# Two grouped-query attentions as one stream of heads each, with another rounding order in the first layer's feed-forward mean and another exponential shift

### Which function is being tuned?

```python
def L1_attn(x, Wq, Wk, Wv, Wo):                     # self-attention
    q, k, v = heads(x @ Wq), heads(x @ Wk), heads(x @ Wv)
    q = q * cos + rotate_half(q) * cos
    k = k * cos + rotate_half(k) * cos
    p = softmax(q @ k.T * HD ** -0.5)               # each k, v serves 4 query heads
    return (p @ v) @ Wo

def L2_xattn(h, enc, mask, Wq, bq, Wk, bk, Wv, bv, Wo, qn_w, kn_w):
    q, k, v = heads(h @ Wq + bq), heads(enc @ Wk + bk), heads(enc @ Wv + bv)
    q, k = rmsnorm(q, qn_w), rmsnorm(k, kn_w)       # over the head width
    p = softmax(q @ k.T * HD ** -0.5 + mask)
    return (p @ v) @ Wo
```

### What does the change do?

The loop over groups goes in both attentions. Keys and values of all four heads are projected first, then 64 units run in one stream, and the queries of a head are projected between the units of the heads before it, into a ring of three. In the cross-attention the keys lie with tokens on partitions, are normalised there and turned; the mean of a query's squares comes out of a product with a single column of ones, its inverse root is taken by GpSimd and is multiplied into the scores together with the mask; the value and key biases are added by VectorE. The last four heads' results lie in the room of keys and values that are no longer read. The next stage's weights are asked for after the stage's own groups, no longer before. In the first layer, the query projection takes its two halves of the width in the other order, the shift is -6.375 in place of -6.5, and the feed-forward's mean is the sum that ScalarE accumulates beside GELU. New code (lines without a minus are added, with the old ones where they are short):

```diff
-    SHIFTS = (-6.5, -6.375)
+    SHIFTS = (-6.375, -6.375)
...
-                    for c in (1, 0):
+                    for c in range(DC):
                         mm = pe.matmul(bank[n % 4][:, :], self.wq[:, i, c, :],
                                        core.x_T[:, c, half * HALF:(half + 1) * HALF],
-                                       start=(c == 1), stop=(c == 0))
+                                       start=(c == 0), stop=(c == DC - 1))
...
-                    dve.tensor_scalar(factor, moments[:, :, 0], -1.0, None, ALU.mult).then_inc(d.sem, 1)
+                    dve.tensor_scalar(factor, self.h_sum, -1.0 / self.F, None, ALU.mult).then_inc(d.sem, 1)
...
-                    act.activation(hidden[:, t, :], hidden[:, t, :], ACT.Gelu).then_inc(a.sem, 1)
+                    act.activation(hidden[:, t, :], hidden[:, t, :], ACT.Gelu,
+                                   accum_out=self.h_sum[:, t:t + 1]).then_inc(a.sem, 1)
...
 class L1Attention, run:
+        def q_item(pe, h, half):
+            n = 2 * h + half
+            if half == 0 and h % self.R == 0:
+                pe.wait_ge(q_turned, h // self.R + 1)
+            if n >= 2:
+                pe.wait_ge(q_copied, n - 1)
+            else:
+                pe.wait_ge(k_copied, 2 * self.HKV)
+            w = self.turned[h // self.R % 2]
+            r = h % self.R
+            for c in range(DC):
+                mm = pe.matmul(bank[half][:, :], w[:, c, r * P:(r + 1) * P],
+                               core.x_T[:, c, half * HALF:(half + 1) * HALF], start=(c == 0), stop=(c == DC - 1))
+            mm.then_inc(q_ready, 1)
...
+                sp.wait_ge(kv_turned, 1)
+                self.group_load(core, sp, 1)
+                for i in range(2, self.HKV):
+
+                    sp.wait_ge(q_turned, i - 1)
+                    self.group_load(core, sp, i)
                 load_next(sp)
...
+                pe.wait_ge(self.kv_loaded, 32)
+                for n in range(NT):
+                    if n >= 2:
+                        pe.wait_ge(v_copied, n - 1)
+                    for c in range(DC):
+                        mm = pe.matmul(bank[2 + n % 2][:, :], core.x_T[:, c, n * P:(n + 1) * P], self.wv[:, c, :],
+                                       start=(c == 0), stop=(c == DC - 1))
+                    mm.then_inc(v_ready, 1)
+                    g, half = divmod(n, 2)
+                    if n == 0:
+                        pe.wait_ge(kv_turned, 1)
+                    if n >= 2:
+                        pe.wait_ge(k_copied, n - 1)
+                    for c in range(DC):
+                        mm = pe.matmul(bank[half][:, :], turned_wk[:, c, g * P:(g + 1) * P],
+                                       core.x_T[:, c, half * HALF:(half + 1) * HALF],
+                                       start=(c == 0), stop=(c == DC - 1))
+                    mm.then_inc(k_ready, 1)
+                for half in range(2):
+                    q_item(pe, 0, half)
+                pe.wait_ge(v_copied, NT)
+                for s in range(self.UNITS + attn.VALUES_LAG):
+                    h, b = divmod(s, B)
+                    if s < self.UNITS:
+                        if b == 0:
+                            pe.wait_ge(q_copied, 2 * (h + 1))
+                        attn.scores(pe, base, s, [(q_T[:, h % self.Q_RING, b * S:(b + 1) * S],
+                                                   k_T[:, h // self.R, b * S:(b + 1) * S])])
+                    u = s - attn.VALUES_LAG
+                    if 0 <= u < self.UNITS:
+                        attn.values_T(pe, base, u,
+                                      lambda kt: v[:, u // B // self.R, u % B * QT + kt, :])
+                    if 0 <= s - attn.TURN_LAG < self.UNITS:
+                        attn.turn(pe, base, s - attn.TURN_LAG)
+                    if b % 2 == 0 and h + 1 < self.H:
+                        q_item(pe, h + 1, b // 2)
...
+                def rotate_queries(h, half):
+                    dve.wait_ge(q_ready, 2 * h + half + 1)
+                    dst = q_T[:, h % self.Q_RING, half * HALF:(half + 1) * HALF].rearrange("p (b s) -> p b s", b=2)
+                    dve.scalar_tensor_tensor(dst, bank[half][:, :].rearrange("p (b s) -> p b s", b=2),
+                                             self.HD ** -0.5, cos, ALU.mult, ALU.mult).then_inc(q_copied, 1)
+                for n in range(2 * self.HKV):
+                    g, half = divmod(n, 2)
+                    dve.wait_ge(k_ready, n + 1)
+                    dst = k_T[:, g, half * HALF:(half + 1) * HALF].rearrange("p (b s) -> p b s", b=2)
+                    dve.tensor_tensor(dst, bank[half][:, :].rearrange("p (b s) -> p b s", b=2), cos,
+                                      ALU.mult).then_inc(k_copied, 1)
+                for half in range(2):
+                    rotate_queries(0, half)
+                for s in range(self.UNITS + attn.OUT_LAG):
+                    h, b = divmod(s, B)
+                    if s < self.UNITS:
+                        attn.row_max(dve, base, s)
+                    if 0 <= s - 1 < self.UNITS:
+                        attn.normalise(dve, base, s - 1)
+                    if b % 2 == 0 and h + 1 < self.H:
+                        rotate_queries(h + 1, b // 2)
+                    u = s - attn.OUT_LAG
+                    if 0 <= u < self.UNITS:
+                        b = u % B
+                        attn.copy_values_T(dve, base, u, attended_T[u // B][:, b * S:(b + 1) * S])
...
 class L2Cross, run:
+                def k_tile(n):
+                    if n >= 4:
+                        pe.wait_ge(k_biased, n - 3)
+                    for c in range(DC):
+                        mm = pe.matmul(bank[n % 4][:, :], core.ctx_T[:, c, n * P:(n + 1) * P], self.wk[:, c, :],
+                                       start=(c == 0), stop=(c == DC - 1))
+                    mm.then_inc(k_ready, 1)
+                def v_tile(n):
+                    if n >= 4:
+                        pe.wait_ge(v_copied, n - 3)
+                    for c in range(DC):
+                        mm = pe.matmul(bank[4 + n % 4][:, :], core.ctx_T[:, c, n * P:(n + 1) * P], self.wv[:, c, :],
+                                       start=(c == 0), stop=(c == DC - 1))
+                    mm.then_inc(v_ready, 1)
+                def turn_keys(n):
+                    pe.wait_ge(k_scaled, n + 1)
+                    if n >= 4:
+                        pe.wait_ge(k_placed, n - 3)
+                    elif n >= 2:
+                        pe.wait_ge(v_copied, 5 + n)
+                    for g in range(self.HKV):
+                        mm = pe.transpose(bank[TURNED_AT[n % 4]][:, g * P:(g + 1) * P],
+                                          k_tok[:, n, g * P:(g + 1) * P], core.ident[:, :])
+                    mm.then_inc(k_turned, 1)
+                def q_item(h, half):
+                    if half == 0 and h % self.R == 0:
+                        i = h // self.R
+                        pe.wait_ge(self.q_loaded[i % 2], 16 * (i // 2 + 1))
+                    if h >= 1:
+                        pe.wait_ge(q_copied, 2 * h + half - 1)
+                        if half == 1:
+                            pe.wait_ge(eps_added, h)
+                    else:
+                        pe.wait_ge(k_biased, NT)
+                    r = h % self.R
+                    for c in range(DC):
+                        mm = pe.matmul(bank[half][:, :], self.wq[h // self.R % 2][:, c, r * P:(r + 1) * P],
+                                       core.x_T[:, c, spans[half]], start=(c == 0), stop=(c == DC - 1))
+                    mm.then_inc(q_ready, 1)
+                def q_means(h):
+                    pe.wait_ge(q_copied, 2 * h + 2)
+                    for t in range(2 * B):
+                        mm = pe.matmul(means[:, t:t + 1], squares[:, t // 4, t % 4 * P:(t % 4 + 1) * P],
+                                       core.ones[:, 0:1], start=True, stop=True)
+                    mm.then_inc(q_averaged, 1)
+                def queries(s):
+                    for h in heads_at(s, -8):
+                        q_item(h, 0)
+                    for h in heads_at(s, -7):
+                        q_item(h, 1)
+                    for h in heads_at(s, -6):
+                        q_means(h)
+                pe.wait_ge(self.kv_loaded, KV_LOADS)
+                for n in range(NT):
+                    k_tile(n)
+                for n in range(NT):
+                    v_tile(n)
+                for s in range(-8, 0):
+                    queries(s)
+                    turn_keys(s + 8)
+                pe.wait_ge(v_copied, NT)
+                pe.wait_ge(k_placed, NT)
+                for s in range(UNITS + attn.VALUES_LAG):
+                    h, b = divmod(s, B)
+                    if s < UNITS:
+                        if b == 0:
+                            pe.wait_ge(q_copied, 2 * (h + 1))
```

(178 more changed lines are left out.)

357 lines of the change are left out of this document (79 added, 278 removed).

### What did one profiled run look like?

One profiled execution on the slowest core, in us unless ns is written; L12 is line 12 of the kernel. 1 busy time (PEld: TensorE's weight loads), 2 busy tenths in 40 slices (PEclk: granted clock), 3 DMA queues, 4 the chain that ended last, 5 costly groups with the idle time before them and its releaser, 6 DMA issues. The chain is left out here.

```text
span 2762.8 us, 32044 instructions
## 1 busy us (share of the span) xinstructions
PE 2139.8 (77%) x10593; PEld 1308.6 (47%) x10596; DVE 1254.7 (45%) x3451; ACT 866.4 (31%) x1901; POOL 310.4 (11%) x431
## 2 busy tenths in 40 slices
PE   2888885034998978888438689999979998889987
PEld 0333443012666845445314435654756665544444
DVE  2000896985555435554543634554322123326532
ACT  0000563224334314443342135554212222314421
POOL 0000343211000011110101000000011112010000
PEclk9999666555999988998769889998989999899998
DMA  4221001010000010000101010000001110100000
GB/s 116 52 55 35 1 1 40 0 44 20 12 11 11 0 48 16 16 16 8 21 10 46 1 47 1 11 11 0 0 24 35 34 34 1 10 18 1 1 1 16
DMA packets 99438, 57.14 MB, mean 21 GB/s; under 512 B 64826, under 2 KB 94345, under 8 KB 99018
## 3 DMA queue, kind: packets, MB, share of 16 engines
q1 hardware_dynamic: 83954, 51.71, 6.7%
q10 hardware_dynamic: 15384, 4.13, 0.8%
HBM read 51.95 MB, written 2.82 MB: 20 GB/s over the span
## 5 line engine op out<-in xcount | busy, mean ns | idle before, releaser
L226 PE MATMUL banks<-work 128*128 128x256 f32 (+1 forms) x784 | 234.4, 432 | 69.5 <-POOL work L2671 37.8
L304 PE MATMUL banks<-probs_T,work 128*128 128x256 f32 (+1 forms) x768 | 200.0, 386 | 12.0 <-DVE work L340 11.7
L226 PEld LDWEIGHTS banks<-work 128*128 128x128 f32 (+1 forms) x784 | 154.4, 217 | 105.5 <-issue 55.8
L3246 PE MATMUL banks<-weights_even,x_T 128*128 128x384 f32 x512 | 177.7, 492 | 10.0 <-PEq L3162 10.0
L256 ACT ACTIVATE probs<-masked_scores,neg_max 128x256 f32<-128x256 f32 (+1 forms) x264 | 131.4, 498 | 143.4 <-DVE neg_max L243 142.9
L427 POOL TENSOR_SCALAR norm_rstd<-norm_moments 128x1 f32<-128x1 f32 x96 | 24.2, 252 | 1333.3 <-DVE norm_moments L416 1333.0
L436 ACT ACTIVATE x_T<-banks 128x256 f32<-128x256 f32 x96 | 36.8, 383 | 383.1 <-PE banks L393 381.8
L451 PE MATMUL banks<-weights_odd,work 128*128 128x256 f32 (+1 forms) x656 | 146.8, 383 | 3.9 <-PEq L3619 1.1
L304 PEld LDWEIGHTS banks<-probs_T,work 128*128 128x128 f32 (+1 forms) x768 | 118.9, 171 | 64.4 <-issue 36.1
L727 PE MATMUL banks<-work 9*128 9x512 bf16 x1024 | 137.1, 628 | 0.0
L451 PEld LDWEIGHTS banks<-weights_odd,work 128*128 128x128 f32 (+1 forms) x656 | 124.5, 192 | 22.4 <-issue 5.2
(11 more groups left out here) (437 smaller groups left out, 4033.9 us busy)
## 6 DMA issues: line engine op xcount, KB each, us to landing
work<-input_pieces SPq DMA_DIRECT2D x144, 48.0 KB
weights_even<-in_L_ffn_w_gate SPq DMA_DIRECT2D x16, 192.0 KB, 2.6
weights_even<-in_L_ffn_w_up SPq DMA_DIRECT2D x16, 192.0 KB, 3.7
weights_even<-in_L_ffn_w_down SPq DMA_DIRECT2D x8, 384.0 KB, 4.5
weights_even<-in_L_ffn_w SPq DMA_DIRECT2D x2, 1024.0 KB
weights_odd<-in_L_attn_Wo SPq DMA_DIRECT2D x1, 2048.0 KB
weights_odd<-in_L_attn_Wq SPq DMA_DIRECT2D x8, 256.0 KB
weights_even<-in_L_xattn_W_o SPq DMA_DIRECT2D x8, 256.0 KB, 2.7
```

The lines of the kernel that those rows point to most:

```text
L226: mm = pe.matmul(out[:, qt, 0:n], q[:, qt * P:(qt + 1) * P], k[:, 0:n], start=(i == 0), stop=(i == len(parts) - 1))
L304: mm = pe.matmul(self.value_bank[u % 2][rows, 0:S], w, self.probs_T[:, u % 3, kt * S:(kt + 1) * S], start=(kt == 0), stop=(kt == QT - 1))
L3246: mm = pe.matmul(bank[2 * n + s % 2][:, 0:self.W], core.x_T[:, c, t * P:(t + 1) * P], self.w_in[k][:, c, n, :], start=(c == 0), stop=(c == ...
```

### How long did it take before?

| what | us |
|---|---|
| median of 3 runs (2766.54 to 2770.66) | 2766.81 |
| the profiled execution | 2764.71 |
| its span in the profile | 2762.8 |
| TensorE busy (share of the span) | 2139.8 (77%) |
| VectorE busy | 1254.7 (45%) |
| ScalarE busy | 866.4 (31%) |
| GpSimd busy | 310.4 (11%) |

### Did it help?

New time over old: 0.9684, so faster.

The changed kernel took 2680.47 us (median of 3 runs, 2679.41 to 2682.04) against 2766.81 us; the ratio is 0.9684, 95% interval 0.9662 to 0.9706. The span of the profiled execution fell by 85.1 us, from 2762.8 to 2677.7 us. The forecast was 2661 us.

The account below looks back on a forecast made before the run. TensorE was taken to bound both rebuilt stages. About 19 us less in layer 1's self-attention and 86 less in layer 2's cross-attention, with other edits one or two us at most, gave 2661 us, range 2640 to 2690.

Parts of the forecast that it names:

- The cross-attention, 86 us forecast: Layer 2's cross-attention: dropped averaging, spreading, bias products, reciprocals and serial heads take the stage from 357 to about 271 us.
- Its two ends: Layer 2's cross-attention stage: about 357 us before the change and about 271 us after it.
- The one-column means: Layer 2's cross-attention: 16 x 1.8 us = 29 us, estimated from 16 records of 0.11 us each.
- The term for what surrounds the stream: Layer 2's cross-attention after: the first keys' norm chain and the last drain take some 14 us.
- The self-attention, 19 us forecast: Layer 1's self-attention: one stream of 64 units, VectorE under TensorE's 3.0 us per unit; 251 to 232 us.
- The reason given for those 19 us: Layer 1's self-attention: 6.3 us of each group are filling and draining, which one stream does only once.
- The strongest way to slower: Layer 2's finely interleaved stream runs at half clock: stage 526 us, kernel 2917 us; slower in all had chance 0.03.

### Why was the prediction right or wrong?

**The outcome.** The kernel became 86 us faster (2766.81 to 2680.47 us), where 106 were forecast. The main cause is that TensorE, which sets the pace of the cross-attention, is busy there for less time: that sublayer fell by 82.2 us (427.25 to 345.06), and between the same two points inside it TensorE's busy time fell by 72.2 us and its idle time by 10.5. Of the 72.2 us, 54.6 are products that were dropped or replaced (means, values and value bias, 104.1 us before and 49.5 after); some 16 are products that both kernels make in the same number and shape, at a mean granted clock of 0.98 in place of 0.90. That TensorE sets the pace was shown by leaving out seven of the eight mean products of each head, which took 26.0 us off.

**The cross-attention, 86 us forecast, 82.2 measured: right in direction and nearly in size.** The forecast named what goes: averaging over 512-wide streams, spreading of inverses, bias products, reciprocals, the serial head of every group. Its two ends were both low, 357 us where 361.9 were measured between the start of the stage and its output projection, and 271 where 279.2 were, so 86 is nearer than either end by some luck. What the runs put on its parts: with the value products in their old form (one-row bias products, 128-wide pieces) alone, the sublayer took 22.9 us more; with the stream cut into four that each fill and drain, 9.7 us more. The old mean products, put back on the queries, cost TensorE time of their own too (69 us over a kernel with one mean per head), but that run made the spreading four times as dear as it had been, so it gives the sign and not the old price. By the traces alone, the averages and spreads before were 57.5 us busy and the one-column means and key turns after are 35.6: some 22 us. If these parts add up, which no run tested, they make 55 of the 82. The other 27 were not tested one by one. What the traces show there is that the old groups ran much of their seams at 1.2 GHz: the granted clock was 0.77 in the last 12.4 us of a group's projections, 0.92 in the 16 units of a group, and 0.90 over the sublayer, against 0.98 after. What this was worth can be estimated from rows: the products that both kernels share were 16 us less busy after (267.5 to 251.4), and the old value and bias products were 46.6 us busy in the kernel before but 38.3 where they were put back and the clock stayed at 1.0. Together that is some 24 us of TensorE's time. The forecast did not name this gain: its sum for the stage after simply took every product at a pace read at full clock. No run changed the clock alone, and none shows what let it fall in the old groups, so how the 27 us divide between the clock and the serial seams stays open.

**The one-column means (eight products a head, each with a single column of ones), 29 us forecast: right.** They are 30.2 us busy, and 1.71 us from start to start per head where 1.8 was estimated from the pace of the turns.

**The term for what surrounds the stream was too small.** 14 us were set aside for the first keys' norm chain and the last drain of the pipeline. The first 50 us of the stage (1596.7 to 1646.7) hold the keys, at half the clock to begin with (16.5 us, where the values, as many products of the same width, took 13.7), and several waits of about a microsecond for ScalarE, and in the stream the values wait 7.8 us for VectorE's late copies, which the forecast did not have at all. The stage took 279 us where 271 were forecast.

**The self-attention, 19 us forecast, 9.8 measured: the step that failed.** The forecast said that VectorE, with the rotation added, stays under TensorE's 3.0 us per unit, and so took two units with the query piece between them at TensorE's own pace, about 6.1 us. By its load VectorE does stay under (110.5 us busy of 180, though the program has half a rotation per unit where the forecast counted a quarter), but in its program the rotation stands ahead of the copy out, and waits for a query piece that TensorE makes at the end of the unit. The copy behind it comes late, TensorE's next values wait 0.34 us for it, and with what it costs around the wait a pair takes 6.63 us. With the copy put ahead of the rotation, and nothing else changed, the self-attention took 296.2 in place of 310.4 us and the kernel 2664.09 us. Had the order been so, this stage would have given 24 us.

**The reason given for those 19 us was wrong as well.** They were put down to filling and draining once in place of four times. With the new stream cut back into four that fill and drain, the self-attention took 309.2 us, no longer than the one stream; that cut also spared nine late copies, some 5 us, so three seams cost about 4 us by this estimate, and not 19. At such a seam only 0.64 us of TensorE was idle, with scores and query pieces of the next group in its program. The 6.3 us of a group before were real: at one seam of that kernel TensorE waited 0.97 us at the turn of the loop and 2.33 us for the first exponential with no other product ready, and the granted clock was 0.72 over the 6 us that hold the second wait. The number of streams alone does not bring them; the reading that fits both traces is that they came from projections that stood apart from the units.

**The strongest way to slower did not come.** The forecast's worst case was that TensorE, with query pieces between the units, would fall to half its clock. The stream kept the clock: 1.00 in 180 us of the self-attention's stream, 0.99 in the 229 us of the cross-attention's.

**The sum, 2661 forecast and 2680 measured.** The 19 us between them are 9 in the self-attention, 4 in the cross-attention and 6 in the other ten sublayers, all of one sign. Of these 6, 3.6 are scatter of the first sublayer, and 2.3 stand in layer 3's cross-attention in all eight profiles with the new code, without a known cause. The range of 2640 to 2690 us held them all, and so did not depend on the self-attention's step being right.

### What carries over to other kernels?

When work moves into another engine's stream, read the order of that engine's program and not only its busy share: an instruction that waits for something late holds up all that stands behind it, however idle the engine is. Before a gap is put down to a pipeline's filling, look at what else could run in it; here independent products placed between the units filled most of it, in one stream or in four. When a stage is summed up from paces, say at which clock they were read: the cross-attention before ran at a granted clock of 0.90, and by the rows a part of its gain goes with the clock. A bias added by a one-row product can cost TensorE more than the products that it goes with (0.61 against 0.45 us here); where VectorE empties the bank anyhow, it can add the bias there.

### What did the hardware show?

A one-row product between full ones was dear: 32 of them added 19.4 us, 0.61 us each, where a float32 product over 128 rows and 128 columns took 0.22 us (64 of them 14.3 us). About 0.2 us of the 0.61 appears in the products next to them, which go from 0.45 to 0.65 us a pair. The Trainium skill, page "TensorEngine Tiling (Array Packing)", section "Key Properties", says that a change of tiling mode, not of tile, drains TensorE. The rows are in keeping with it: the same 128-wide products without one-row products between them ran at their own pace, and no run here shows which mode a one-row product was run in.

One-row products on four rows that lie 32 partitions apart took 0.96 us for four; on one and the same row 1.91 us for two. The Trainium skill, page "TensorE: Matmul & The Clock Gate", section "Why this matters for your kernels", says that products with few rows run at the same time if their operands lie in different blocks of 32 partitions. The traces agree: four times as cheap here.

Products of a single column took 0.11 us a record with their weights of 128 x 128: 16 records of a head in 1.71 us. That is about as dear as the two 512-wide averages that they replace (1.84 us); what they save is the spreading, since their result lies on 128 partitions already.
